# The first of four state-space recurrences: sum over the states by TensorE in two PSUM banks, products shared out anew between VectorE and GpSimd

## The diff under test

In group 0 only:

- GpSimd makes the products with C of all 16 states, in two tiles in turn (`hc`, `hv`), and adds nothing. VectorE makes none of them.
- TensorE sums them: for each state and half, one float32 matmul with the identity as weights accumulates the product into bank E[h] (`sum_state`). It stands in the piece o of the next state, behind the selector matmul of B.
- GpSimd also makes the product with B of states 2, 5, 8, 11 and 14, two states ahead, into `hh` or `xw`; TensorE spreads that row of B into E[2] and ScalarE copies it into `wb`. VectorE scans these states out of SBUF, with no product of its own.
- In B1, VectorE reads the sum from E[h] instead of `cv`.

Groups 1 to 3 keep their division of work.

```diff
--- before.py
+++ after.py
@@ -200,12 +200,20 @@
     cb = sb("cb", [P, 2, G])
     hv = sb("hv", [P, HV, G])
 
+    AHEAD = (2, 5, 8, 11, 14)
+    ASK = {max(0, k - 3): n for n, k in enumerate(AHEAD)}
+    MAKE = {max(0, k - 2): n for n, k in enumerate(AHEAD)}
+
+    def ahead(i, k):
+
+        return i == 0 and k in AHEAD
+
     def by_vector(i, k):
-        return i == 0 and k % 4 == 3
-
-    def rows_by(vector, i, k):
-
-        return sum(by_vector(i_, k_) == vector for i_ in range(i + 1) for k_ in range(NS if i_ < i else k))
+
+        return NS * i + k - sum(ahead(0, k_) for k_ in range(NS if i else k))
+
+    def next_by_vector(i, k):
+        return next((k_ for k_ in range(k + 1, NS) if not ahead(i, k_)), NS)
 
     carry = sb("carry", [P, NS, HV])
     oT = hT
@@ -295,15 +303,22 @@
                 power("f_var", "f_pow", powF, rsF, i, 0, 2)
             elif p == "F5":
                 power("f_var", "f_pow", powF, rsF, i, 1, 2)
+            elif p[0] == "N" and i == 0 and k in MAKE:
+                n = MAKE[k]
+                if n == 0:
+                    at_least(pool, s["dx_ready"], i, HV, HV)
+                elif n >= 2:
+                    pool.wait_ge(s["scan_done"], HV * (AHEAD[n - 2] + 1))
+                pool.wait_ge(s["Bb_kept"], n + 1)
+                pool.tensor_tensor((hh, xw)[n % 2][:, :, :], dx[:, :, :], wb[:, n % 2, :].unsqueeze(1).to_broadcast([P, HV, G]), ALU.mult).then_inc(s["dbx_ahead"], 1)
+            elif p[0] == "o" and i == 0:
+                if k >= 2:
+                    pool.wait_ge(s["y_psum"], HV * (k - 1))
+                weigh_state(i, k, (hc, hv)[k % 2])
             elif p[0] == "o" and k > 0:
-
-                if by_vector(i, k):
-                    pool.wait_ge(s["hv_ready"], rows_by(True, i, k + 1))
-                    at_least(pool, s["y_acc"], i, NS - 1, k - 1)
-                else:
-                    weigh_state(i, k, hc)
-                    pool.wait_ge(s["hc_ready"], rows_by(False, i, k + 1))
-                pool.tensor_tensor(cv[:, :, :], cv[:, :, :], (hv if by_vector(i, k) else hc)[:, :, :], ALU.add).then_inc(s["y_acc"], 1)
+                weigh_state(i, k, hc)
+                at_least(pool, s["hc_ready"], i, NS, k + 1)
+                pool.tensor_tensor(cv[:, :, :], cv[:, :, :], hc[:, :, :], ALU.add).then_inc(s["y_acc"], 1)
             elif p == "o0":
                 weigh_state(i, 0, cv)
             elif p == "B4":
@@ -325,9 +340,9 @@
 
         def weigh_state(i, k, dst):
             at_least(pool, s["scan_done"], i, HV * NS, HV * (k + 1))
-            pool.wait_ge(s["cb_ready"], rows_by(False, i, k + 1))
-            if k > 1:
-                at_least(pool, s["y_acc"], i, NS - 1, k - 1)
+            at_least(pool, s["cb_ready"], i, NS, k + 1)
+            if i > 0 and k > 1:
+                at_least(pool, s["y_acc"], i - 1, NS - 1, k - 1)
             pool.tensor_tensor(dst[:, :, :], hs[:, k % HS, :, :], cb[:, k % 2, :].unsqueeze(1).to_broadcast([P, HV, G]), ALU.mult).then_inc(s["hc_ready"], 1)
 
         return piece
@@ -377,10 +392,16 @@
                     at_least(act, s["pre_ready"], i, HV, h + 1)
                     at_least(act, s["dx_ready"], i, HV)
                     act.activation(dl[:, h, :], S[2 * h][:, :], ACT.Softplus, bias=col("b_dt", h)).then_inc(s["delta_ready"], 1)
-            elif p[0] == "N" and not by_vector(i, k):
+            elif p[0] == "N":
                 at_least(act, s["Cb_ready"], i, NS, k + 1)
-                at_least(act, s["hc_ready"], 0, 0, rows_by(False, i, k - 1) if k > 1 else rows_by(False, i, 0))
+                at_least(act, s["hc_ready"], i, NS, max(0, k - 1))
                 act.activation(cb[:, k % 2, :], S[0][:, :], ACT.Copy).then_inc(s["cb_ready"], 1)
+                if i == 0 and k in ASK:
+                    n = ASK[k]
+                    act.wait_ge(s["Bb_ahead"], n + 1)
+                    if n >= 2:
+                        act.wait_ge(s["dbx_ahead"], n - 1)
+                    act.activation(wb[:, n % 2, :], E[2][:, :], ACT.Copy).then_inc(s["Bb_kept"], 1)
             elif p[0] == "o" and not ends_batch(i):
                 at_least(act, s["scan_done"], i, HV * NS, HV * (k + 1))
                 act.activation(carry[:, k, :], hs[:, k % HS, :, G - 1], ACT.Copy).then_inc(s["carry_kept"], 1)
@@ -495,13 +516,24 @@
             elif p[0] == "N":
 
                 if k > 0:
-                    pe.wait_ge(*(s["hv_ready"], rows_by(True, i, k)) if by_vector(i, k - 1) else (s["cb_ready"], rows_by(False, i, k)))
+                    at_least(pe, s["cb_ready"], i, NS, k)
                 else:
                     at_least(pe, s["delta_ready"], i, HV, HV)
                 pe.matmul(S[0][:, :], sel[:, NS + k, :], bc3[:, :], start=True, stop=True).then_inc(s["Cb_ready"], 1)
-            elif p[0] == "o" and k + 1 < NS:
-                at_least(pe, s["scan_done"], i, HV * NS, HV * k + 1)
-                pe.matmul(S[2][:, :], sel[:, k + 1, :], bc3[:, :], start=True, stop=True).then_inc(s["Bb_ready"], 1)
+                if i == 0 and k in ASK:
+                    n = ASK[k]
+                    if n >= 1:
+                        pe.wait_ge(s["Bb_kept"], n)
+                    pe.matmul(E[2][:, :], sel[:, AHEAD[n], :], bc3[:, :], start=True, stop=True).then_inc(s["Bb_ahead"], 1)
+            elif p[0] == "o":
+                after = next_by_vector(i, k)
+                if after < NS and not ahead(i, k):
+                    at_least(pe, s["scan_done"], i, HV * NS, HV * k + 1)
+                    pe.matmul(S[2][:, :], sel[:, after, :], bc3[:, :], start=True, stop=True).then_inc(s["Bb_ready"], 1)
+                if i == 0 and k > 0:
+                    sum_state(k - 1)
+            elif p == "B1" and i == 0:
+                sum_state(NS - 1)
             elif p == "B3":
                 for h in range(HV):
                     at_least(pe, s["yg_ready"], i, HV, h + 1)
@@ -588,6 +620,11 @@
                 at_least(pe, s["foT_ready"], e, 1, 1)
                 turn(E[0], yT).then_inc(s["moT_ready"], 1)
 
+        def sum_state(k):
+            pe.wait_ge(s["hc_ready"], k + 1)
+            for h in range(HV):
+                pe.matmul(E[h][:, :], ident[:, :], (hc, hv)[k % 2][:, h, :], start=(k == 0), stop=(k == NS - 1)).then_inc(s["y_psum"], 1)
+
         def ring_free(e, kind, n):
 
             if BEFORE[kind, n] is not None:
@@ -714,32 +751,32 @@
             elif p[0] == "N":
                 if k == 0:
                     at_least(V, s["dx_ready"], i, HV, HV)
+                if ahead(i, k):
+                    return
                 at_least(V, s["scan_done"], i, HV * NS, HV * k)
-                at_least(V, s["Bb_ready"], i, NS, k + 1)
+                V.wait_ge(s["Bb_ready"], by_vector(i, k + 1))
                 V.tensor_tensor(dbx[:, :, :], dx[:, :, :], S[2][:, :].unsqueeze(1).to_broadcast([P, HV, G]), ALU.mult).then_inc(s["dbx_done"], 1)
             elif p[0] == "n":
+                drive = (hh, xw)[AHEAD.index(k) % 2] if ahead(i, k) else dbx
                 for q, h in enumerate(LATER_FIRST):
                     at_least(V, s["dA_ready"], i, HV * NS, HV * k + q + 1)
                     if q == 0:
-                        at_least(V, s["dbx_done"], i, NS, k + 1)
-                        at_least(V, s["hc_ready"], 0, 0, rows_by(False, i, max(0, k + 1 - HS)))
+                        V.wait_ge(*(s["dbx_ahead"], AHEAD.index(k) + 1) if ahead(i, k) else (s["dbx_done"], by_vector(i, k + 1)))
+                        at_least(V, s["hc_ready"], i, NS, max(0, k + 1 - HS))
                         at_least(V, s["carry_kept"], i - i // GPB, NS, 0 if ends_batch(i) else max(0, k + 1 - HS))
-                    V.tensor_tensor_scan(hs[:, k % HS, h, :], dA[:, (HV * k + q) % DA, :], dbx[:, h, :], carry[:, k, h:h + 1],
+                    V.tensor_tensor_scan(hs[:, k % HS, h, :], dA[:, (HV * k + q) % DA, :], drive[:, h, :], carry[:, k, h:h + 1],
                                          ALU.mult, ALU.add).then_inc(s["scan_done"], 1)
-            elif p[0] == "o" and by_vector(i, k):
-                at_least(V, s["scan_done"], i, HV * NS, HV * (k + 1))
-                at_least(V, s["Cb_ready"], i, NS, k + 1)
-                at_least(V, s["y_acc"], i, NS - 1, k - 4)
-                V.tensor_tensor(hv[:, :, :], hs[:, k % HS, :, :], S[0][:, :].unsqueeze(1).to_broadcast([P, HV, G]), ALU.mult).then_inc(s["hv_ready"], 1)
             elif p == "B1":
                 if ends_batch(i):
                     wait()
                     at_least(V, s["scan_done"], i, HV * NS, HV * NS)
                     inc(V.memset(carry[:, :, :], 0.0))
                 for h in range(HV):
-                    if h == 0:
-                        at_least(V, s["y_acc"], i, NS - 1, NS - 1)
-                    inc(V.scalar_tensor_tensor(cv[:, h, :], xc[:, h, :], col("D_skip", h), cv[:, h, :], ALU.mult, ALU.add))
+                    if i == 0:
```

(4 more changed lines are left out.)

## What the kernel has to compute

```python
K, N, R, ED = 4, 16, 64, 256
...
dt, Bm, Cm = jnp.split(xc @ W_xproj.T, [R, R + N], axis=-1)
delta = jax.nn.softplus(dt @ W_dt.T + b_dt)
A = -jnp.exp(A_log)
dA = jnp.exp(delta[..., None] * A)
dBx = delta[..., None] * Bm[:, :, None, :] * xc[..., None]
def step(h, t):
    dA_t, dBx_t, C_t = t
    h = dA_t * h + dBx_t
    return (h, jnp.einsum('ben,bn->be', h, C_t))
...
y = ys.transpose(1, 0, 2) + D_skip * xc
y = y * jax.nn.silu(z)
return y @ W_out.T
```

## Where the time went without the edit

| | before |
|---|---|
| time, median of 3 runs | 1420.85 us |
| time of the profiled execution | 1419.12 us |
| span of the profiled execution | 1417.3 us |
| TensorE busy | 1098.8 us (78%) |
| VectorE busy | 975.5 us (69%) |
| ScalarE busy | 714.4 us (50%) |
| GpSimd busy | 614.4 us (43%) |
| granted TensorE clock, mean | 0.887 |

### One profiled run, no edit

The page is one execution under the profiler, slowest core; times in us unless marked ns, Lnnn a source line. Parts: engine busy times, 40 slices in busy tenths (PEclk is TensorE's granted clock), DMA queues, the critical chain, the costliest instruction groups (busy, mean ns, idle before and its releaser), DMA issues.

```text
span 1417.3 us, 13196 instructions
## 1 busy us (share of the span) xinstructions
PE 1098.8 (78%) x3858; PEld 574.3 (41%) x3858; DVE 975.5 (69%) x2190; ACT 714.4 (50%) x1368; POOL 614.4 (43%) x426
## 2 busy tenths in 40 slices
PE   3225968787887878688877776868986899999796
PEld 1002323332332333333333534535553556556565
DVE  5965788678866886477667787656645535549787
ACT  7505663476437653443433524434562358746564
POOL 1970787158733965022023573454433131225222
PEclk8556989988998989589898989989998999999898
DMA  6000000000000000200001000000000200000000
GB/s 213 0 0 1 0 1 0 1 0 0 0 1 1 0 1 13 89 0 0 1 14 53 1 0 1 1 1 0 1 1 1 67 0 1 8 1 8 0 8 8
DMA packets 11271, 17.76 MB, mean 13 GB/s; under 512 B 1304, under 2 KB 7584, under 8 KB 10688
## 3 DMA queue, kind: packets, MB, share of 16 engines
q1 hardware_dynamic: 11200, 16.93, 3.6%
HBM read 15.88 MB, written 1.05 MB: 12 GB/s over the span
## 4 chain that ended last, share of the span: by engine, by line
PE 38%; DVE 11%; ACT 7%; POOL 3%; issue 3%; POOLq 0%; DVEq 0%; ACTq 0%
PE bankE L1833 6%; PE bankE L1218 3%; ACT b_pr L1116 2%; PE bankS L1796 2%; PE bankE L1750 2%; PE bankE L1280 2%; PE bankS L1750 2%; PE bankS L1781 2%; PE bankS L1753 1%; PE bankE L1239 1%; PE bankE L615 1%; PE bankE L1753 1%; PE bankS L1723 1%; PE bankE L575 1%; PE bankE L608 1%
## 5 line engine op out<-in xcount | busy, mean ns | idle before, releaser
L727 DVE TENSOR_TENSOR_SCAN hs<-dA,carry,bankS 128x512 f32<-128x512 f32 x128 | 156.7, 1265 | 3.2
L331 POOL TENSOR_TENSOR hc<-hs,cb 128x1024 f32<-128x1024 f32 x56 | 131.9, 2356 | 35.1 <-DVE hs L727 32.3
L306 POOL TENSOR_TENSOR cv<-cv,hc 128x1024 f32<-128x1024 f32 x56 | 132.1, 2358 | 4.4
L1708 ACT ACTIVATE c_h<-bankE,C 128x512 f32<-128x512 f32 x144 | 98.7, 687 | 52.4 <-PE bankE L1833 50.1
L1602 POOL TENSOR_TENSOR c_acc<-c_acc,c_tw 128x512 f32<-128x512 f32 x32 | 46.0, 1436 | 159.1 <-DVE c_tw L1927 159.0
L439 ACT ACTIVATE sg<-bankE,C 128x512 f32<-128x512 f32 x80 | 54.9, 687 | 82.5 <-PE bankE L575 82.4
L719 DVE TENSOR_TENSOR bankS<-dx,bankS 128x1024 f32<-128x1024 f32 x64 | 78.3, 1223 | 6.7 <-PE bankS L504 6.1
L1833 PE MATMUL bankE<-c_fH,c_w1H 128*128 128x512 f32 x144 | 80.9, 562 | 1.1 <-ACT c_h L1708 1.1
L392 ACT ACTIVATE dA<-dl,Aneg 128x512 f32<-128x512 f32 x128 | 80.2, 708 | 0.1
L615 PE MATMUL bankE<-hh,f 128*128 128x512 f32 x128 | 70.4, 631 | 10.3 <-DVE hh L837 10.3
L538 PE MATMUL bankE<-h2T,wg 128*128 128x512 f32 x128 | 72.1, 646 | 3.5 <-ACT sg L420 1.4
(11 more groups left out here) (516 smaller groups left out, 2877.8 us busy)
## 6 DMA issues: line engine op xcount, KB each, us to landing
c_w<-in_w SPq DMA_DIRECT2D x1, 2304.0 KB, 8.7
X<-in_x SPq DMA_DIRECT2D x4, 256.0 KB, 4.1
wg<-in_gate_T SPq DMA_DIRECT2D x1, 1024.0 KB, 7.5
wu<-in_up_T SPq DMA_DIRECT2D x1, 1024.0 KB, 9.5
f<-in_w SPq DMA_DIRECT2D x1, 1024.0 KB, 7.2
out<-X SPq DMA_DIRECT2D x4, 256.0 KB, 2.3
b_wq<-in_Wqkv SPq DMA_DIRECT2D x1, 768.0 KB, 4.4
g<-in_sw SPq DMA_DIRECT2D x2, 256.0 KB, 3.4
```

Of the source, the lines that this page charges most:

```text
L306: pool.tensor_tensor(cv[:, :, :], cv[:, :, :], (hv if by_vector(i, k) else hc)[:, :, :], ALU.add).then_inc(s["y_acc"], 1)
L331: pool.tensor_tensor(dst[:, :, :], hs[:, k % HS, :, :], cb[:, k % 2, :].unsqueeze(1).to_broadcast([P, HV, G]), ALU.mult).then_inc(s["hc_re ...
L727: V.tensor_tensor_scan(hs[:, k % HS, h, :], dA[:, (HV * k + q) % DA, :], dbx[:, h, :], carry[:, k, h:h + 1], ALU.mult, ALU.add).then_inc(s ...
L1708: act.activation(h[:, n % 3, :], E[k % 2][:, :], ACT.Gelu_apprx_tanh, bias=col("b1_3", k)).then_inc(s["fs_ready"], 1)
```

## On the chip

New time over old: 0.996, so close to no change.

| | before | changed |
|---|---|---|
| median of the runs | 1420.82 us | 1415.3 us (1407.43 to 1423.98) |
| ratio to before, 95% interval | | 0.996 (0.9944 to 0.9976) |
| profiled execution, time / span | 1419.12 / 1417.3 us | 1420.11 / 1418.3 us |
| first product with B (VectorE) begins | 27.65 us | 29.12 us |
| close of group 0 begins | 99.69 us | 98.60 us |

The change makes the kernel 5.5 us faster by the medians, 0.4%. One of the 20 runs of before took 1595.93 us, a slow one that the ratio leaves out; the other 19 lie between 1418.83 and 1423.05 us. The profiled execution of the changed kernel is one of its longer ones (1420.1 us), so its total isn't a measure of the gain; its recurrence is, counted from the first product with B, and there 2.6 us were won (69.48 us against 72.04). That product began 1.5 us later than in the profile of before, by work ahead of any edit.

A forecast was written before the change was run, and what follows sets the result against it. The prediction took GpSimd, with VectorE close behind, to bound the first recurrence. A 14 us earlier close, less 2 to 5 us for TensorE's clock and about 1 for hand-overs, gave about 10.5 us net: 1410 us, range 1403 to 1419.

The forecast's parts named there:

- The largest term of the sum: VectorE in group 0: nine products of 1.23 us go, 11.1 us; the 32 scans stay at 1.27 us, ending near 82.1 us.
- the recurrence bounds the start of the program and that its gain carries to the end: First recurrence: nothing runs beside it, all later work needs it; savings move the program's end almost one for one.
- GpSimd would no longer end the group: Group 0: GpSimd goes from 27 to 21 operations of 2.35 us, ending near 81 us if never waiting.
- counted at 2.35 + 1 us: End of group 0: GpSimd's last product after the last scan, 2.35 us, then the last sum, about 1 us.
- TensorE would be granted the higher clock after some states: TensorE in the recurrence: busy without a gap at the low level, granted 2.4 GHz and keeping it for most states.
- The way to the other side: TensorE stays at 1.2 GHz, needs 72 us from 34 us on; close 5 us later than before, kernel 1426 us.
- new hand-overs cost about 1 us: Recurrence: the new hand-overs between four engines take about 1 us from the gain.
- the clock 2 to 5 us: TensorE in the recurrence: the first states at the low clock and relapses to it cost 2 to 5 us.
- the 14 us counted: Close of group 0: begins near 85.5 us instead of 99.7, a gain of 14 us before the costs.

## Review

### Why the prediction was right in range and direction, and wrong about VectorE

The forecast was 1410 us with a range of 1403 to 1419 us and a gain of about 10.5 us; the change measured 1415.3 us, a gain of 5.5 us. The main cause of the missing half is that the scans whose drive (the product with B) GpSimd had made in SBUF were blocked by GpSimd's own work: ten scans took 24.4 us, where 12.7 us were counted. That the time lies in the range is owed to its width of 16 us, and is luck as far as VectorE goes. The largest term of the sum came out as nothing, and the direction is owed to two other effects, the end of GpSimd's backlog (2.8 us) and the faster projection (1.8 us).

- **That the recurrence bounds the start of the program and that its gain carries to the end: held.** The time from the first product with B to the close of the group fell by 2.6 us in the change, by 5.6 us with the products copied to PSUM, by 7.0 us with them back on VectorE, and by 9.9 us with the copies and the sum placed later in TensorE's order. The medians of these kernels fell by 5.5, 9.2, 8.6 and 14.5 us. Another 2.1 us were won between the close and the first expert matmul in each of them, 1.8 of these in the projection. By that matmul the gains are 4.7, 7.7, 9.1 and 12.0 us, and what is left of the medians comes later.
- **That VectorE would win 11.1 us, from nine products taken away while "the 32 scans of 1.27 us stay": failed.** The products went, 9 x 1.23 us. But the ten scans of the five states prepared by GpSimd cost 11.7 us more (24.4 - 12.7), so VectorE's last scan ended 65.8 us after the first product with B; before, its last product had ended after 65.5 us. The term of 11.1 us was worth nothing. The cause is shown from two sides. With the five products back on VectorE, into PSUM, no scan took more than 1.281 us, and the close came 4.5 us sooner although VectorE had 6.1 us more to do. With the products still on GpSimd but copied to PSUM by ScalarE, the scans took 1.27 us, GpSimd's products with C fell from 2.56 and 2.59 us to 2.35 us, and the close came 3.1 us sooner. In the total the two kernels took 1413.2 and 1412.4 us against the change's 1415.3 us, and the intervals of their ratios touch that of the change, so the proof is in the scans and the close. The error was to take the duration of a scan from rows in which one of its two long inputs lay in PSUM, and to use it for scans with both in SBUF beside a busy GpSimd.
- The Trainium skill says this on its page "SBUF — State Buffer", section "SBUF: two separate sides": a VectorE operation with two SBUF inputs and a GpSimd operation that reads SBUF exclude each other for the whole instruction, and whoever starts first holds the pair of ports. The trace of the change agrees for the scan: one that started under a GpSimd product took 3.30 us and ended 1.1 us after it, and a product that started 0.2 us behind a scan took 3.18 us in place of 2.35.
- **That GpSimd would no longer end the group: held.** VectorE's wait at the close fell from 6.51 to 3.69 us, the last product and its sum, which had been counted at 2.35 + 1 us. These 2.82 us, less the 0.26 us by which VectorE's own work ended later, are the 2.56 us won at the close.
- **That TensorE would be granted the higher clock after some states: held.** The granted clock was 0.50 up to 40 us, 1.00 from 44 us, and fell back twice, to 0.75 and 0.76 in stretches of 4 us. From 34 to 94 us it was 0.86 on average against 0.50, and the projection took 1.98 us against 3.78. The way to the other side, a clock that stays at 1.2 GHz and a close 5 us later, did not come about (its own sum, 34 + 72 = 106 us, would have been 6.3 us later than the old close at 99.7). When the old kernel was given the same load of matmuls with their result unused, the clock rose to 0.89 but the time stayed (ratio 0.9997): TensorE idled 12.5 us ahead of the projection, and the clock had fallen.
- **That new hand-overs cost about 1 us and the clock 2 to 5 us: hidden in the change, and larger behind it.** In the change VectorE is busy or blocked for 58.8 of 60 us, so no hand-over shows. Freed from the block, it stood idle for 8.8 us, on rows of B, on copied products, and on GpSimd's chain, whose rows of C TensorE spread only behind a sum. With the sum moved behind the next row of C the idle time was 4.7 us and the kernel took 1406.6 us, 14.5 us below its before. At the close that kernel won 9.9 of the 14 us counted, and it needed drives in PSUM and another order on TensorE for it. The granted clock of its recurrence was also higher (0.91 against 0.81), so the share of the order alone stays open. The largest wait left inside the recurrence, 2.90 us, was for a copy that ScalarE made behind four decays.
- **Open:** the runs of the change spread over 16.5 us, those of before over 4 us. In the change's profile the lead had turned into a lag by the last group of the first layer (the input of its expert work was ready at 566.3 us, before at 562.7), with a granted clock of 0.76 and 0.75 in the windows from 350 to 380 us and 500 to 530 us where it was 0.83 in the kernel before. The granted clock goes along with the time. Of the 20 runs of the change the three shortest (1407.4 to 1408.1 us) had a mean of 0.913, and the four longest (1420.1 to 1424.0 us) 0.897 to 0.900. In those two windows it was 0.83 and 0.83 in the profile with the copied products (1419.2 us), 0.93 and 0.93 with the products back on VectorE (1413.0 us), and 0.97 and 0.97 with the sum placed later (1403.7 us). Whether the clock makes the time or both have one cause isn't shown: no two profiles of the same kernel at different times are there to compare, and the old kernel with the unused matmuls, which raised the clock inside the recurrence alone, didn't scatter (1418.96 to 1422.93 us).

### What to carry to other kernels

When work moves to GpSimd, ask where its result will lie and who reads it. Here scans with both long inputs in SBUF took turns with GpSimd's products, and each of ten scans of 1.27 us grew by 1.2 us on average, as much as the nine products taken from VectorE saved. Price an instruction from rows with the same places of its inputs, not only the same shape. And when a chain of four engines is relieved at one point, look at the in-order queue of each for a hand-over that stands behind a longer operation: moving the sum behind one spreading matmul was worth 4.3 us at the close, once the block was gone, with the granted clock of TensorE risen alongside.

### What the runs showed of the hardware that was not expected

- The scan takes part in the block: with its drive in SBUF it took 1.26 us when it started first and up to 3.30 us when GpSimd had started first; with its drive in PSUM it took 1.25 to 1.28 us beside a GpSimd that was busy for 46.9 of 60 us, although its other input and its start values lay in SBUF.
- GpSimd pays as well: a product of 2.35 us took 3.18 us when such a scan was under way.
- The copy that lifts the block is cheap where ScalarE has room: ten copies of 0.6 us from SBUF to PSUM, against 11.7 us of blocked scans. But it queues behind ScalarE's other work: one pair of scans waited 3.94 us for its copies.
- Since GpSimd can't write PSUM itself, by the Trainium skill's page "PSUM — Partial Sum Buffer", section "The four PSUM rules", the copy went over ScalarE; no run here tries the direct way.
